# Table entries loaded in pairs, list ends blanked from ScalarE's queue, M in another bank

## The edit

Each tile's two table entries lie side by side and are loaded by one call without run-time assertions, on SyncE and on TensorE. The eight blank stores of the list ends move from SyncE's queue to ScalarE's, one after each of the first eight tiles. M goes to bank bA. VectorE copies the first group's M before it selects the other groups' expert matrices, TensorE's order in the first groups is new, and so is that of a few steps of VectorE around the first table.

```diff
@@ -39,6 +39,7 @@
 QR = REGION // P
 BLANK = E * QR - 1
 NOBODY = 1 << 20
+IN_RANGE = "sums of products of the tiles' own numbers with columns that hold at most a single one"
 TILES = (2 * TOK + E * (P - 1)) // P
 
 
@@ -199,7 +200,7 @@
         taken = [sb(f"taken{n}", [P, 1]) for n in range(len(STAGES))]
         free = [sb(f"free{n}", [P, 1]) for n in range(len(STAGES))]
         pick = [sb(f"pick{n}", [P, t1 - t0]) for n, (_, t0, t1) in enumerate(STAGES)]
-        table = sb("table", [1, 2 * TILES], I32)
+        table = sb("table", [1, TILES, 2], I32)
         blank = sb("blank", [P, ROW])
         tail = sb("tail", [1, E], I32)
 
@@ -220,7 +221,7 @@
         z_act = [b[:, 0:FF // 2] for b in zb]
         z_dve = [b[:, 0:FF // 2] for b in (bA, bB)]
         hid_ps = [b[:, 0:S] for b in (tb[0], tb[1], yb[0], yb[1])]
-        M_ps = [zb[0][:, 0:D], zb[1][:, 0:(G - 1) * D]]
+        M_ps = [bA[:, 0:D], bA[:, D:G * D]]
         v_ps = bB[0:A, 0:B]
         style_ps = bB[:, 256:256 + 2 * B]
         se_ps, hyp1_ps, hyp2_ps, sty1_ps = style_ps[0:SE, 0:B], style_ps[:, 0:B], style_ps[:, 0:B], style_ps[0:HALF, 0:B]
@@ -293,8 +294,10 @@
             sp.dma_start(rows[BLANK], blank[:, :]).then_inc(blanked, 16)
 
             def fetch(j):
-                which = sp.value_load(table[0:1, j:j + 1], min_val=0, max_val=BLANK)
-                expert = sp.value_load(table[0:1, TILES + j:TILES + j + 1], min_val=0, max_val=E - 1)
+                _, (which, expert) = nc.values_load_multi_w_load_instructions(
+                    table[0:1, j, :], engines=[mybir.EngineType.SP], min_val=0, max_val=BLANK,
+                    skip_runtime_bounds_check_because=IN_RANGE)
+                expert = nc.s_assert_within(expert, 0, E - 1, skip_runtime_bounds_check_because=IN_RANGE)
                 need(sp, yb2_done, j - NW + 1)
                 sp.dma_start(wst[j % NW][:, :], wpack[bass.ds(expert, 1)].rearrange("o p c -> p (o c)")).then_inc(ld_w[j % NW], 16)
                 need(sp, ysb_done, j - NX + 1)
@@ -309,11 +312,6 @@
                     sp.wait_ge(blanked, 16 * (E + 1))
                 for j in range(t0, t1):
                     fetch(j)
-                if n == 0:
-                    sp.wait_ge(tail_done, 1)
-                    for e in range(E):
-                        begin = sp.value_load(tail[0:1, e:e + 1], min_val=e * REGION, max_val=e * REGION + TOK)
-                        sp.dma_start(rows.rearrange("q p c -> (q p) c")[bass.ds(begin, P)], blank[:, :]).then_inc(blanked, 16)
 
             for i in range(NY):
                 sp.wait_ge(sent[i], 16 * len(range(i, TILES, NY)))
@@ -519,11 +517,15 @@
                 need(act, sent[j % NY], 16 * (j // NY))
                 sc.activation(ysb[j % NY][:, :], yb2[j % 2][:, :], ACT.Copy, scale=xrow[j % NX][:, D + 1:D + 2]).then_inc(ysb_done, 1)
 
+            act.wait_ge(tail_done, 1)
             relu(0)
             for j in range(TILES):
                 if j + 1 < TILES:
                     relu(j + 1)
                 gated(j)
+                if j < E:
+                    begin = act.value_load(tail[0:1, j:j + 1], min_val=j * REGION, max_val=j * REGION + TOK)
+                    act.dma_start(rows.rearrange("q p c -> (q p) c")[bass.ds(begin, P)], blank[:, :]).then_inc(blanked, 16)
 
         @block.vector
         def _(dve):
@@ -561,11 +563,11 @@
             dve.wait_ge(v_done, 1)
             v.tensor_copy(rest[0:A, :, A], v_ps).then_inc(rest_done, 1)
 
-            select(GB, B)
             dve.wait_ge(M_done, 1)
             for j in range(GB):
                 r = slice(HALF * j, HALF * (j + 1))
                 v.tensor_copy(M2[r, 0, j * D:(j + 1) * D], M_ps[0][r, :]).then_inc(M2_done, 1)
+            select(GB, B)
 
             def style_step(n, out, ps, col, relu, rows=P):
                 dve.wait_ge(style_mm, n)
@@ -689,8 +691,8 @@
             def table_out(n):
                 _, t0, t1 = STAGES[n]
                 dve.wait_ge(table_mm, n + 1)
-                link(v.tensor_scalar(table[:, t0:t1], table_ps(n, 0), float(BLANK), None, ALU.add))
-                v.tensor_copy(table[:, TILES + t0:TILES + t1], table_ps(n, 1)).then_inc(table_done, 1)
+                link(v.tensor_scalar(table[:, t0:t1, 0], table_ps(n, 0), float(BLANK), None, ALU.add))
+                v.tensor_copy(table[:, t0:t1, 1], table_ps(n, 1)).then_inc(table_done, 1)
 
             dve.wait_ge(style_mm, 1)
             v.tensor_copy(se_sb[:, :], se_ps).then_inc(style_ev, 1)
@@ -730,14 +732,14 @@
             minus_mean(2, 1)
             choose(1)
             affine(3)
-            second_moments(3)
             place(1)
             table_used(0)
+            second_moments(3)
             over_time(2)
             table_pick(0)
             style_affine(2)
+            minus_mean(3, 1)
             table_out(0)
-            minus_mean(3, 1)
             choose(2)
             over_time(3)
             place(2)
@@ -870,37 +872,35 @@
                 te.matmul(table_ps(n, 1), q_expert, pick[n][:, :], start=True, stop=True).then_inc(table_mm, 1)
 
             pe.wait_ge(ld_adapt, 16)
-            down(0)
             pe.wait_ge(oh_done, 1)
             te.matmul(v_ps, eb_sb, oh_v[:, :], start=True, stop=False)
             te.matmul(v_ps, demb_sb, oh_d[:, :], start=False, stop=True).then_inc(v_done, 1)
+            down(0)
             pe.wait_ge(w_sel_done, 1)
             pe.wait_ge(rest_done, 1)
             combine(0, M_ps[0]).then_inc(M_done, 1)
             down(1)
-            pe.wait_ge(M2_done, GB)
             residual(0)
-            up(0)
             down(2)
-            down(3)
             pe.wait_ge(subj_onehot, 1)
             pe.wait_ge(ld_style, 16)
             te.matmul(se_ps, subj_sb, oh_s[:, :], start=True, stop=True).then_inc(style_mm, 1)
+            down(3)
+            pe.wait_ge(style_ev, 1)
+            te.matmul(hyp1_ps, hw1_sb, se_sb[:, :], start=True, stop=True).then_inc(style_mm, 1)
+            up(0)
+            pe.wait_ge(style_ev, 2)
+            te.matmul(hyp2_ps, hw2_sb, hyp_h[:, :], start=True, stop=True).then_inc(style_mm, 1)
             pe.wait_ge(w_sel_done, 2)
             for g in range(1, G):
                 last = combine(g, M_ps[1][:, (g - 1) * D:g * D])
             last.then_inc(M_done, 1)
-            pe.wait_ge(style_ev, 1)
-            te.matmul(hyp1_ps, hw1_sb, se_sb[:, :], start=True, stop=True).then_inc(style_mm, 1)
-            pe.wait_ge(style_ev, 2)
-            te.matmul(hyp2_ps, hw2_sb, hyp_h[:, :], start=True, stop=True).then_inc(style_mm, 1)
             pe.wait_ge(style_ev, 3)
             te.matmul(sty1_ps, sw1_sb, hyp_o[:, :], start=True, stop=True).then_inc(style_mm, 1)
+            residual(1)
             pe.wait_ge(style_ev, 4)
             te.matmul(gz_ps, sw2_sb[:, 0:D], sty_h[:, :], start=True, stop=True)
             te.matmul(bz_ps, sw2_sb[:, D:2 * D], sty_h[:, :], start=True, stop=True).then_inc(style_mm, 1)
-            pe.wait_ge(M1_done, GB)
-            residual(1)
             up(1)
             residual(2)
             up(2)
@@ -958,7 +958,9 @@
 
             def know(j):
                 pe.wait_ge(table_done, [n for n, (_, t0, t1) in enumerate(STAGES) if t0 <= j < t1][0] + 1)
-                expert[j] = pe.value_load(table[0:1, TILES + j:TILES + j + 1], min_val=0, max_val=E - 1)
+                _, (expert[j],) = nc.values_load_multi_w_load_instructions(
+                    table[0:1, j, 1:2], engines=[mybir.EngineType.PE], min_val=0, max_val=E - 1,
+                    skip_runtime_bounds_check_because=IN_RANGE)
 
             know(0)
             turn(0)
```

## The program it belongs to

```python
# layer 0
hidden = gelu(einsum('bsd,ad->bsa', x, down_W) + down_b)
expert_out = einsum('bsa,boa->bso', hidden, expert_W[idx]) + expert_b[idx][:, None, :]
hidden = where(valid, expert_out, hidden) + domain_emb[idx][:, None, :]
x = layernorm(einsum('bsa,da->bsd', hidden, up_W) + up_b + x) * ln_gamma + ln_beta
# layer 1
h = layernorm(x) * ln_g + ln_b
h_norm = (h - h.mean(1)) * rsqrt(h.var(1) + 1e-08)
gamma, beta = split(style_mlp(subj_emb[subject_ids]), 2)
h_flat = (h_norm * (softplus(gamma) + 1e-08) + beta).reshape(-1, 128)
gates, idx = top_k(softmax(h_flat @ router_w), 2)     # gates then divided by their sum
hid = relu(einsum('nd,edf->nef', h_flat, exp_w1) + exp_b1)      # 8 experts, 512 wide
eout = einsum('nef,efd->ned', hid, exp_w2) + exp_b2
out = x + sum of gate * eout over the two chosen experts
```

## Where the time went without the edit

| | before |
|---|---|
| median of 3 runs | 205.97 us (203.6 to 206.12) |
| the profiled execution: time, span | 202.69 us, 200.9 us |
| TensorE busy | 124.5 us (62%) |
| VectorE busy | 94.2 us (47%) |
| GpSimd busy | 77.8 us (39%) |
| ScalarE busy | 74.0 us (37%) |
| DMA | 27.71 MB, mean 138 GB/s |
| chain that ended last | PE 28%, SPq 20%, DVE 18%, issue 13%, DMA 9% |

### Profiler output for the unedited kernel

How to read it: one execution, slowest core, us unless ns; L and a number is a source line. 1 busy time by engine, 2 the same in 40 slices (tenths; PEclk the granted TensorE clock), 3 DMA queues, 4 the chain that set the end, 5 groups by cost and what they waited for, 6 DMA issues and landing times.

```text
span 200.9 us, 3820 instructions
## 1 busy us (share of the span) xinstructions
PE 124.5 (62%) x886; PEld 109.9 (55%) x886; DVE 94.2 (47%) x420; ACT 74.0 (37%) x211; POOL 77.8 (39%) x93
## 2 busy tenths in 40 slices
PE   0399395535417070394990499998987989988000
PEld 0175393414216060293990499887977979887000
DVE  2731658966766530514450046444543545544054
ACT  2116655756646230022340134443543434434000
POOL 8510000027667275572542015434352543534300
PEclk9999759555555555588897579999999999999855
DMA  6604600001111174651742667776777666740196
GB/s 167 236 0 147 271 2 3 0 2 53 53 41 53 24 216 120 183 134 38 226 128 75 178 160 209 219 212 189 192 215 214 186 189 198 220 138 1 9 395 223
DMA packets 18003, 27.71 MB, mean 138 GB/s; under 512 B 2985, under 2 KB 10286, under 8 KB 17856
## 3 DMA queue, kind: packets, MB, share of 16 engines
q1 hardware_dynamic: 15280, 20.38, 35.8%
q0 software_dynamic: 2272, 4.24, 6.0%
q10 hardware_dynamic: 432, 2.88, 4.1%
HBM read 21.60 MB, written 6.33 MB: 139 GB/s over the span
## 4 chain that ended last, share of the span: by engine, by line
PE 28%; SPq 20%; DVE 18%; issue 13%; DMA 9%; another core or an unknown queue 5%; ACT 3%; POOL 1%; POOLq 0%; DVEq 0%
PE yb L953 6%; PE zb L940 5%; SPq L296 4%; SPq L299 4%; SPq L297 4%; SPq L302 4%; DMA xrow<-rows 3%; DMA xT<-x_t 3%; PE zb L811 3%; PE bA L940 2%; PE zb L821 2%; DMA y<-ys 2%; SPq L315 2%; SPq L316 2%
## 5 line engine op out<-in xcount | busy, mean ns | idle before, releaser
L384 POOL DMA_INDIRECT ys<-ysb,xrow x39 | 38.3, 983 | 57.6 <-ACT ysb L520 44.9
L373 POOL DMA_INDIRECT rows<-packed_rows,slot x32 | 31.7, 991 | 49.5 <-issue 41.3
L953 PE MATMUL yb<-w_sb,act 128*128 x312 | 42.9, 282 | 0.7 <-issue 0.7
L953 PEld LDWEIGHTS yb<-w_sb,act 128*128 128x128 f32 x312 | 39.7, 199 | 0.9 <-issue 0.9
L514 ACT ACTIVATE act<-zb,wst 128x128 f32<-128x128 f32 x78 | 24.1, 359 | 28.1 <-PE zb L940 13.5
L520 ACT ACTIVATE ysb<-yb,xrow 128x128 f32<-128x128 f32 x39 | 15.7, 402 | 44.7 <-DVE yb L770 34.6
L940 PE MATMUL zb<-hT,wst 128*128 128x128 f32 x156 | 27.3, 301 | 6.4 <-DVE hT L757 5.4
L940 PEld LDWEIGHTS zb<-hT,wst 128*128 128x128 f32 x156 | 22.3, 207 | 10.0 <-issue 9.5
L764 DVE TENSOR_SCALAR act<-bA,wst 128x128 f32<-128x128 f32 x40 | 12.2, 347 | 17.2 <-PE bA L940 14.5
L764 DVE TENSOR_SCALAR act<-bB,wst 128x128 f32<-128x128 f32 x38 | 11.6, 346 | 16.6 <-PE bB L940 12.3
L770 DVE TENSOR_TENSOR yb<-yb,wst 128x128 f32<-128x128 f32 x39 | 11.4, 292 | 14.5 <-PE yb L953 9.4
(11 more groups left out here) (146 smaller groups left out, 151.3 us busy)
## 6 DMA issues: line engine op xcount, KB each, us to landing
wst<-wpack SPq DMA_DIRECT2D x39, 322.0 KB
xrow<-rows SPq DMA_DIRECT2D x39, 65.0 KB
w_sb<-w ACTq DMA_DIRECT2D x1, 2048.0 KB, 7.5
y<-ys SPq DMA_DIRECT2D x4, 512.0 KB, 5.0
result<-x SPq DMA_DIRECT2D x4, 256.0 KB, 2.3
xT<-x_t SPq DMA_DIRECT2D x1, 768.0 KB, 7.8
ys<-ysb,xrow POOLq DMA_INDIRECT x39
rows<-blank SPq DMA_DIRECT2D x9, 65.0 KB
```

Of the source, the lines that this page charges most:

```text
L373: gp.indirect_dma_start(out=rows.rearrange("q p c -> (q p) c"), out_offset=bass.IndirectOffsetOnAxis(ap=slot[:, i, k:k + 1].bitcast(U32), ...
L384: gp.indirect_dma_start(out=ys[:, :], out_offset=bass.IndirectOffsetOnAxis(ap=xrow[j % NX][:, D:D + 1].bitcast(U32), axis=0), in_=ysb[j % ...
L953: mm = te.matmul(yb[j % 2][:, 0:D], act_t[j % 2][:, f, :], mine[:, f, :], start=(f == 0), stop=(f == FC - 1))
```

## A guess before measuring

SyncE's fetch queue was taken to bound the second half. Stores 7, pace 9 and front 3, less 2 for ScalarE, made 17 us off 205.97: 188 us predicted, 8 times in 10 between 180 and 197.

## Timing with the edit

The kernel now needs 11.3% less time.

The kernel after takes 182.51 us, the median of 10 runs (180.63 to 187.22), against 205.99 us before in the same comparison (10 runs). The ratio is 0.8867, 95% interval 0.8817 to 0.8918: 23.3 us of 205.99 are gone. The profiled execution of the kernel after took 184.56 us, more than its median, and that of before 202.69 us, less than its own; the two traces differ by 18.2 us (spans 200.9 and 182.7) and so understate the gain.

The account below looks back on a forecast made before the run.

Parts of the forecast that it names:

- The fetch queue sets the pace of the tiles: Tile loop: dropping one load and the assertions cuts SyncE's fetch from 2.18 to 1.5 us, below TensorE's 1.90; gain 9 us.
- The waits for transfers: Tile loop: transfers, at 191 GB/s, must come faster and leave some waits, so 9 of 12.5 us are counted.
- The blank stores hold up the queue: After the ninth fetch: eight blank stores block SyncE's queue 8.12 us, TensorE idles 7.36 us; moving them gains about 7 us.
- stretch of 69.5 us: Tiles from 112.70 to 182.20 us: about 30 tiles, which at 1.90 us each would take 57 us.
- the slow pace: Tiles after the stall: fetches slower than TensorE's 1.90 us a tile lose 12.5 us, most of it recoverable.
- a little more: Clock during the stall: it falls there, so some unsized extra gain may come beyond the 17 us.
- ScalarE pays for the stores: First eight tiles: eight stores of about 1 us each beside ScalarE's relus and gate bring it near TensorE's pace; cost 2 us.
- The front gives 3 us: Before the first tile: residual(1) runs ahead of ScalarE's M copy, first group's copy and moments come earlier; gain 3 us.
- The sum: Whole kernel: 7 + 9 + 3 - 2 = 17 us off 205.97 us, giving about 188 us.
- The other side: First tiles: paired load still costs two, ScalarE's stores delay relus, TensorE starves; about 203 us; within 2% given 0.05.

## Looking back

### Why the prediction was right, and what was sized too small

The prediction was 188 us in a range of 180 to 197; 182.5 us was measured. The main cause of the outcome is the queue from which SyncE issues each tile's fetch (the load of its weights and of its rows): it was slower than TensorE, with 2.18 us a fetch against 1.90 us a tile, and it was also held up once, for 11.3 us between two fetches. Both were removed: the faster fetches are worth 9 to 12 us, the moved stores 10 to 11, the new front about 3. Step by step:

- **The fetch queue sets the pace of the tiles.** Right. It was read from fetches 2.18 us apart beside tiles that TensorE turns in 1.90 us when fed. The new fetch was estimated at 1.5 us; it measured 1.52 to 1.58 us where SyncE waits for nothing. The pace was credited with 9 us. With the paired loads without assertions alone the kernel took 195.44 us, ratio 0.9486 or 10.6 us of 205.99 (interval 8.2 to 13.0), and with the old loads put back into the new kernel it lost 10.3 us of its gain. The reason that the step gave was too broad in one point: it counted on one load less. Single loads without assertions took 182.63 us, the same as the pair; it is the bounds assertions that cost, about 0.5 us a fetch, and only on SyncE: put back there alone they gave 194.18 us, put back on TensorE alone 183.38 us. The waits for transfers, for which the step kept back 3.5 of its 12.5 us, hardly came: with the queue faster, the DMA queues carried 212 GB/s instead of 191, and TensorE was busy for 98% of the stretch.
- **The blank stores hold up the queue.** The mechanism was right, and this is the term that was sized too small: 7 us for the stall, less 2 us for ScalarE, 5 us net. With the stores moved on top of the paired loads the kernel went from 195.44 to 185.80 us (ratios 0.9486 and 0.9009: 9.8 us); with the stores moved alone it took 195.13 us, ratio 0.9464 or 11.0 us (interval 7.9 to 14.2). Only TensorE's idle time of 7.36 us had been counted. In the kernel before:

```profile
98.88 0.33 SPq L302 DMA_DIRECT2D xrow<-rows  x1
99.99 8.12 SPq L316 DMA_DIRECT2D rows<-blank  x8
110.17 0.35 SPq L302 DMA_DIRECT2D xrow<-rows  x1
```

```profile
103.23 0.27 PE L931 MATMUL tb<-adapt_sb,xrow 128*128 128x128 f32 x1
112.65 0.47 PE L931 MATMUL tb<-adapt_sb,xrow 128*128 128x128 f32 x1 [7.36 <-DMA xrow<-rows]
117.05 0.42 PE L931 MATMUL tb<-adapt_sb,xrow 128*128 128x128 f32 x1
```

  The queue's tenth fetch came 11.3 us after its ninth, and with the stores gone from it 2.3 us: 9.0 us of the queue's time. On TensorE two tiles took 13.8 us (103.23 to 117.05) instead of 3.8: 10.0 us, of which 2.5 are the second one's, which took 4.40 us instead of 1.90 at a low granted clock, as the windows of the kernel before show (the clock is the third number from the end):

```profile
108.00:118.00 10.00, 4.97 (x22) 4.71 (x23) 1.41 (x5) 1.01 (x3) 0.00 (x0) 0.51 0.49 140
118.00:128.00 10.00, 9.47 (x84) 9.26 (x83) 5.07 (x19) 4.42 (x15) 4.91 (x5) 1.00 0.76 207
```

The prediction's stretch of 69.5 us began at 112.70 us, so these 2.5 us were among the 12.5 that it put down to the slow pace, and it named the clock only as "a little more"; they belong to the stall.
- **ScalarE pays for the stores.** 2 us were charged, and no run isolates the charge. The traces show the kind of cost that was meant, of about that size at most: the new kernel's chain of waits passes through ScalarE's first store for 0.9 us (91.01 to 91.93 us), and the seven tiles between 98.08 and 112.93 us take 14.85 us instead of the 13.3 of seven at 1.90, that is 1.6 us more, of which 0.6 fall in the two steps behind the last store (108.16 us). Once TensorE is fed, a store a tile need not cost anything: in the kernel with single loads without assertions the tiles at 96.70, 98.59, 100.49 and 102.39 us follow one another at TensorE's own pace, with stores issued at 97.89, 99.79 and 101.69 us between them.
- **The front gives 3 us.** Right: alone its ratio was 0.9806 (4.0 us, interval 1.4 to 6.6), and on top of the two other parts 0.9009 went to 0.8867 (2.9 us). The new trace starts its first tile 3.65 us earlier. The step said that the residual products of the second group would run ahead of ScalarE's copy of M, and that the first group's moments would no longer stand behind the long select and the style steps. The new trace has both: those products start at 18.78 us without waiting (24.20 us before, behind a wait of 1.87 us), while a wait of 1.16 us for the copy remains one step later, and the moments begin at 16.15 us instead of 19.66. How much each of the moved steps and the new bank gives was not tested.
- **The sum.** 17 us were forecast, 23.3 measured. Along the path from before to after the parts are 10.6 (loads), 9.8 (stores) and 2.9 (front), the first two with some 2.5 us of uncertainty each; with the stores first they are 11.0 and 9.4. Of the 6 us that were missing, most are therefore the stores' (9.8 to 11.0 against 5 net) and one or two the loads'. Part of it no trace can show: the terms were read from an execution of 202.69 us but taken off a median of 205.97, and the new kernel's 182.51 us is only 20.2 us below that execution.
- **The other side.** A paired load that still costs two, and relus that starve TensorE, were the way to 203 us. The first half came nearly true, since dropping the second load saves only 0.1 us a fetch, but it did not matter, because the time was in the assertions; the second half did not come.

### What to carry to other kernels

Look at the interval between the instructions of the queue that feeds the busiest engine, and hold it against that engine's own interval: here 2.18 against 1.90 us was worth about 10 us over the 39 tiles, and anything below 1.90 (1.65 or 1.55) was worth the same. Check values that the program itself has bounded where the check is free (on TensorE here) and not in the feeding queue. Side jobs do not belong in that queue either: 8.1 us of them cost 10 to 11 us by the ratios, since TensorE worked off in the meantime what had been fetched ahead, and came back from its wait at a low clock. When a loss is read from a trace, count it from the last good step to the next good one: the engine's idle time alone, 7.36 us here, left out 2.5 us.

### What the runs showed of the hardware

- Two loads into registers, issued one after the other without assertions, cost only about 0.1 us more a fetch than one paired load, though one load with its assertion takes 0.54 us.
- VectorE stands still for 6.15 to 6.30 us ahead of the fourth group's places in all ten traces, and in the new kernel for 4.40 us more in the first tiles. The timeline names no releaser of this program, only "remote", which stands for another core or an unknown queue:

```profile
77.35 0.22 DVE L652 TENSOR_TENSOR at_k<-oh,bB 128x64 f32<-128x64 f32 x1 [6.21 <-remote]
...
90.28 0.29 DVE L772 TENSOR_TENSOR yb<-yb,wst 128x128 f32<-128x128 f32 x1 [4.40 <-remote]
```

  The matmuls that the first one waits for had ended at about 72.0 us, so some 5 us of it are none of the kernel's own waits, and the first tile stands behind it. The cause was not tested.
- The Trainium skill, "Runtime: NRT & Kernel Launch", section "Instruction fetch mechanics", says that each engine fetches its instructions in blocks through a DMA queue of its own; no run here shows that this is what VectorE waits for.
- With the old loads put back into the new kernel, the profiled execution ran the front's products for M in 0.77 to 0.80 us a pair from 18.29 us on, while the new kernel's trace has 0.47 to 0.49 us for the same pairs; the granted clock reads 1.00 in both, and why they were slower is open. Its first tile came at 84.56 us, that of the five other traces with the new front between 79.10 and 80.12 us, and that of the four with the old front between 82.49 and 84.54 us. So the front's gain of 3 to 4 us shows at the first tile, but a single execution can hide it, and only the ratio over several runs can judge so small a part.
